# Perceiver layer: the context turned by VectorE in 32x32 blocks, its low parts by GpSimd, the query loads issued by SyncE

**Trace summary.** One profiled execution on the slowest core, in us unless ns is written; L12 is line 12 of the kernel. 1 busy time (PEld: TensorE's weight loads), 2 busy tenths in 40 slices (PEclk: granted clock), 3 DMA queues, 4 the chain that ended last, 5 costly groups with the idle time before them and its releaser, 6 DMA issues.

```text
span 1067.7 us, 25475 instructions
## 1 busy us (share of the span) xinstructions
PE 1043.5 (98%) x9059; PEld 955.9 (90%) x9060; DVE 634.3 (59%) x1665; ACT 477.1 (45%) x1129; POOL 238.8 (22%) x413
## 2 busy tenths in 40 slices
PE   9999999999999999999999999799999899999996
PEld 9999999999999999999999999677777688888885
DVE  6641266666666666666666667768888444454220
ACT  4321255555555555545555556532325154554331
POOL 2000212121212121212121211045354323222332
PEclk9999999999999999999999999999999999999998
DMA  9424577565656666565657666365438697577332
GB/s 340 148 80 143 185 244 205 161 198 168 192 171 188 179 181 181 179 184 175 189 172 199 227 170 196 104 225 97 105 92 250 150 338 235 145 257 248 81 77 38
DMA packets 78572, 189.47 MB, mean 177 GB/s; under 512 B 16480, under 2 KB 27104, under 8 KB 74368
## 3 DMA queue, kind: packets, MB, share of 16 engines
q1 hardware_dynamic: 64096, 154.15, 46.5%
q0 software_dynamic: 14368, 33.88, 13.1%
HBM read 148.66 MB, written 44.56 MB: 181 GB/s over the span
## 4 chain that ended last, share of the span: by engine, by line
PE 92%; DMA 2%; DVE 2%; issue 1%; POOL 1%; ACT 0%; POOLq 0%; SPq 0%; DVEq 0%; ACTq 0%
PE bank L1751 18%; PE bank L728 17%; PE bank L719 17%; PE bank L680 9%; PE bank L1589 8%; PE bank L767 6%; PE bank L711 5%; PE bank L786 4%; PE bank L856 3%; PE bank L1657 1%; DMA out_x<-x 1%; PE bank L1623 1%; PE bank L756 1%; PE bank L1666 1%; PE bank L1601 1%
## 5 line engine op out<-in xcount | busy, mean ns | idle before, releaser
L487 ACT ACTIVATE prob<-bank,nmax 128x257 f32<-128x257 f32 x256 | 121.8, 476 | 237.8 <-DVE nmax L635 237.8
L635 DVE TENSOR_REDUCE nmax<-bank 128x1 f32<-128x257 f32 x256 | 108.8, 425 | 153.9 <-PE bank L856 153.8
L728 PE MATMUL bank<-wkv_h,cT_h 128*128 128x256 f32 x512 | 154.5, 302 | 0.0
L719 PE MATMUL bank<-cT_h,wkv_h 128*128 128x256 f32 x512 | 154.3, 301 | 0.0
L728 PE MATMUL bank<-wkv_h,cT_l 128*128 128x256 f32 x512 | 144.6, 282 | 0.0
L719 PE MATMUL bank<-cT_h,wkv_l 128*128 128x256 f32 x512 | 144.3, 282 | 0.0
L728 PE MATMUL bank<-wkv_l,cT_h 128*128 128x256 f32 x512 | 144.1, 282 | 0.0
L719 PE MATMUL bank<-cT_l,wkv_h 128*128 128x256 f32 x512 | 144.0, 281 | 0.0
L382 POOL DMA_DIRECT2D qcat<-q_scratch x128 | 70.2, 555 | 271.5 <-PE bank L856 268.4
L1751 PE MATMUL bank<-w_h,rows_h 128*128 x272 | 108.7, 400 | 0.0
L1751 PE MATMUL bank<-w_l,rows_h 128*128 x272 | 107.3, 394 | 0.0
(11 more groups left out here) (223 smaller groups left out, 2387.2 us busy)
## 6 DMA issues: line engine op xcount, KB each, us to landing
kcat<-k_scratch SPq DMA_DIRECT2D x128, 258.0 KB, 4.2
cx<-in_context SPq DMA_DIRECT2D x32, 1024.0 KB, 7.1
raw<-in_expert_w SPq DMA_DIRECT2D x48, 512.0 KB, 7.0
qcat<-q_scratch POOLq DMA_DIRECT2D x128, 128.0 KB, 3.1
k_scratch<-kT_h SPq DMA_DIRECT2D x32, 258.0 KB, 2.4
k_scratch<-kT_l SPq DMA_DIRECT2D x32, 258.0 KB, 2.6
x_in<-in_x SPq DMA_DIRECT2D x16, 512.0 KB, 7.5
expert_raw<-in_expert_w SPq DMA_DIRECT2D x16, 512.0 KB, 7.7
```

The source lines that it names most:

```text
L487: act.activation(prob[1 - par][:, s, 0:SK], s_ps[s % 2][:, 0:SK], ACT.Exp, bias=nmax[:, 1 - par, s:s + 1], accum_out=sums[:, 1 - par, s:s ...
L635: dve.reduce_max(nmax[:, 1 - par, s:s + 1], s_ps[s % 2][:, 0:SK], AXX, negate=True).then_inc(max_done, 1)
L719: o = pe.matmul(k_ps[:, j * 256:(j + 1) * 256], wkv[w][:, k, j * P:(j + 1) * P], cT[t][:, b % 2, k, :], start=(j == 0 and k == 0 and n == ...
L728: o = pe.matmul(v_ps[:, a * KV:(a + 1) * KV], cT[t][:, b % 2, k, a * P:(a + 1) * P], wkv[w][:, k, KV:2 * KV], start=(a == 0 and k == 0 and ...
```

**Timings so far.**

| | us |
|---|---|
| median of 3 runs | 1069.52 |
| span of the profiled execution | 1067.7 |
| TensorE busy, whole span | 1043.5 |
| in 300 to 500 us: TensorE busy | 200.00 |
| VectorE busy | 134.60 |
| ScalarE busy | 104.80 |
| GpSimd busy | 34.03 |
| granted TensorE clock in that stretch | 1.00 |
| mean busy share of the 16 DMA engines in that stretch | 0.63 |

**Computes.**

```python
def xattn(query, ctx, Wq, Wk, Wv, Wo):       # B 32, sq 32, sk 257, dim 1024
    q = heads(query @ Wq, 32)                # 32 heads of 32
    k = repeat(heads(ctx @ Wk, 8), 4)        # Wk, Wv: 1024 x 256
    v = repeat(heads(ctx @ Wv, 8), 4)
    probs = softmax(einsum('bhqd,bhkd->bhqk', q, k) * 32 ** -0.5)
    return merge(einsum('bhqk,bhkd->bhqd', probs, v)) @ Wo
x = x + xattn(layernorm(x), ctx, Wq, Wk, Wv, Wo)
x = x + attn(layernorm(x), eta)
x = x + ffn(layernorm(x), gate_w, expert_w)
```

**Patch.** The context of a sample is loaded in four quarters of its 1024 columns: partitions 32q to 32q+31 get columns 256q to 256q+255 of eight rows each, so a piece of memory that lies together is 1 KB instead of 8 KB. VectorE turns one group of this tile (128 x 512 elements) with one instruction in 32x32 blocks, from SBUF to a new SBUF tile `cTr` of two buffers; the feature that a partition holds is thereby another than before, and the rows of the key and value weights and of the last context row are loaded in the same new order, in four transfers each. ScalarE writes the high part from `cTr`; GpSimd, no longer VectorE, subtracts to get the low part. The turns of TensorE are gone. The loads of `qcat` move from GpSimd's queue to SyncE's, ahead of the key stores of their step. Turns and high parts stand one or two slots earlier in the order of their engines.

```diff
+PB = 4
+QK = D // PB
+TB = 2 * P // 32
...
-        self.cx = self.at("cx", STAGE, [P, 2, 2, D])
+        self.cx = self.at("cx", STAGE, [P, 2, TB, QK])
...
-def context_rows(context, b):
-    return context[b:b + 1, 0:2 * P, :].rearrange("o (p a) n -> p (o a n)", a=2)
+def context_quarter(context, b, q):
+
+    return context[b, 0:2 * P, q * QK:(q + 1) * QK].rearrange("(i t) n -> i t n", t=TB)
+
+
+def weight_quarter(w, q):
+
+    return w[q * QK:(q + 1) * QK, :].rearrange("(c p) n -> p c n", p=32)
...
+        cTr = [sb("cTr0", [P, 2, 2 * P], F32), sh.at("cTr1", LOW1 + 4 * 4 * SKP + 32, [P, 2, 2 * P])]
...
-            sp.dma_start(cl[:, :], context[:, 2 * P, :]).then_inc(cl_loaded, 16)
+            for q in range(PB):
+                sp.dma_start(cl[:, :].rearrange("b (c q i) -> b c q i", q=PB, i=32)[:, :, q, :],
+                             context[:, 2 * P, q * QK:(q + 1) * QK].rearrange("b (c i) -> b c i", i=32)).then_inc(cl_loaded, 16)
             for n, w in enumerate((wk, wv)):
-                sp.dma_start(wkv_raw[:, :, n * KV:(n + 1) * KV], w.rearrange("(c p) n -> p c n", p=P)).then_inc(wkv_loaded[n], 16)
+                for q in range(PB):
+                    sp.dma_start(wkv_raw[q * 32:(q + 1) * 32, :, n * KV:(n + 1) * KV], weight_quarter(w, q)).then_inc(wkv_loaded[n], 16)
...
+            def load_rows(b):
+                for q in range(PB):
+                    sp.dma_start(cx[q * 32:(q + 1) * 32, b % 2, :, :], context_quarter(context, b, q)).then_inc(cx_loaded[b % 2], 16)
+
             for b in range(2):
-                sp.dma_start(cx[:, b, :, :].rearrange("p a n -> p (a n)"), context_rows(context, b)).then_inc(cx_loaded[b], 16)
+                load_rows(b)
...
-                    sp.wait_ge(cT_done, 4 * b + 4)
-                    sp.dma_start(cx[:, b % 2, :, :].rearrange("p a n -> p (a n)"), context_rows(context, b + 2)).then_inc(cx_loaded[b % 2], 16)
+                    sp.wait_ge(cx_turned, 4 * b + 4)
+                    load_rows(b + 2)
+
+            def load_qcat(b):
+                par, g = b % 2, b // GB
+                sp.wait_ge(q_stored[g % 2], 32 * (g // 2) + 32)
+                for c in range(4):
+                    sp.dma_start(qcat[c * DH:(c + 1) * DH, par, :, :].rearrange("d (g j) n -> d g (j n)", g=4).bitcast(F32),
+                                 q_dram[c // 2, b].rearrange("(g d) n -> d g n", g=4)).then_inc(qcat_loaded[par], 16)
...
                 load_context(b)
+                if b >= 2:
+                    sp.wait_ge(s_done, NG * (b - 1))
+                load_qcat(b)
                 sp.wait_ge(klast_ready, 2 * b + 2)
                 for part, ready in enumerate((kT_h_ready, kT_l_ready)):
                     sp.wait_ge(ready, b + 1)
                     sp.dma_start(k_dram[part, par], kT[part][:, par, :, :].rearrange("p j n -> p (j n)").bitcast(F32)).then_inc(k_stored[part], 16)
-                if b >= 2:
-                    sp.wait_ge(s_done, NG * (b - 1))
...
-            def load_qcat(b):
-                par, g = b % 2, b // GB
-                if b >= 2:
-                    pool.wait_ge(s_done, NG * (b - 1))
-                pool.wait_ge(q_stored[g % 2], 32 * (g // 2) + 32)
-                for c in range(4):
-                    pool.dma_start(qcat[c * DH:(c + 1) * DH, par, :, :].rearrange("d (g j) n -> d g (j n)", g=4).bitcast(F32),
-                                   q_dram[c // 2, b].rearrange("(g d) n -> d g n", g=4)).then_inc(qcat_loaded[par], 16)
+            def context_low(b, m):
+                pool.wait_ge(cT_h_ready, 4 * b + m + 1)
+                high, rest = (part[:, b % 2, 2 * m:2 * m + 2, :].rearrange("p a n -> p (a n)") for part in cT)
+                pool.tensor_tensor(rest, cTr[m % 2][:, :, :].rearrange("p a n -> p (a n)"), high.bitcast(F32), ALU.subtract).then_inc(cT_l_ready, 1)
...
             place_last_keys(0)
-            load_qcat(0)
-            for b in range(1, B):
-                place_last_keys(b)
-                load_vl(b - 1)
-                load_qcat(b)
+            for m in range(4):
+                context_low(0, m)
+            for b in range(B):
+                if b >= 1:
+                    place_last_keys(b)
+                if b + 1 < B:
+                    context_low(b + 1, 0)
+                if b >= 1:
+                    load_vl(b - 1)
+                if b + 1 < B:
+                    for m in range(1, 4):
+                        context_low(b + 1, m)
             load_vl(B - 1)
...
             def context_high(b, m):
                 if b >= 2:
                     act.wait_ge(v_done, b - 1)
-                act.wait_ge(cT_done, 4 * b + m + 1)
-                act.activation(cT[0][:, b % 2, 2 * m:2 * m + 2, :].rearrange("p a n -> p (a n)"), cT_ps[m % 2][:, :], ACT.Copy).then_inc(cT_h_ready, 1)
+                act.wait_ge(cx_turned, 4 * b + m + 1)
+                act.activation(cT[0][:, b % 2, 2 * m:2 * m + 2, :].rearrange("p a n -> p (a n)"),
+                               cTr[m % 2][:, :, :].rearrange("p a n -> p (a n)"), ACT.Copy).then_inc(cT_h_ready, 1)
...
-                    if next_one and s in (2, 4, 6):
-                        context_high(b + 1, s // 2)
-                    if s == 0 and 1 <= b and next_one:
-                        context_high(b + 1, 0)
+                    if next_one and s in (1, 3, 5):
+                        context_high(b + 1, s // 2 + 1)
+                    if s == 7 and b + 2 < B:
+                        context_high(b + 2, 0)
...
-            def context_low(b, m):
-                dve.wait_ge(cT_h_ready, 4 * b + m + 1)
-                high = cT[0][:, b % 2, 2 * m:2 * m + 2, :].rearrange("p a n -> p (a n)").bitcast(F32)
-                dve.tensor_tensor(cT[1][:, b % 2, 2 * m:2 * m + 2, :].rearrange("p a n -> p (a n)"), cT_ps[m % 2][:, :],
-                                  high, ALU.subtract).then_inc(cT_l_ready, 1)
+            def turn_context(b, m):
+
+                if m == 0:
+                    dve.wait_ge(cx_loaded[b % 2], 16 * PB * (b // 2) + 16 * PB)
+                if 4 * b + m >= 2:
+                    dve.wait_ge(cT_l_ready, 4 * b + m - 1)
+                dve.transpose(cTr[m % 2][:, :, :].rearrange("p j (t i) -> p t j i", i=32),
+                              cx[:, b % 2, :, 64 * m:64 * m + 64].rearrange("p t (j k) -> p t j k", k=32)).then_inc(cx_turned, 1)
...
             for m in range(4):
-                context_low(0, m)
-            context_low(1, 0)
+                turn_context(0, m)
+            turn_context(1, 0)
...
+                    if next_one and s in (0, 2, 4):
+                        turn_context(b + 1, s // 2 + 1)
+                    if s == 6 and b + 2 < B:
+                        turn_context(b + 2, 0)
                     if s == 0 and rest:
                         normalize(b - 2, NG - 1)
...
-            def turn_context(b, m):
-                if m == 0:
-                    pe.wait_ge(cx_loaded[b % 2], 16 * (b // 2) + 16)
-                if 4 * b + m >= 2:
-                    pe.wait_ge(cT_l_ready, 4 * b + m - 1)
-                for k in range(2 * m, 2 * m + 2):
-                    for a in range(2):
-                        n = (k % 2) * 2 + a
-                        o = pe.transpose(cT_ps[m % 2][:, n * P:(n + 1) * P], cx[:, b % 2, a, k * P:(k + 1) * P], ident[:, :])
-                o.then_inc(cT_done, 1)
...
-            for m in range(4):
-                turn_context(0, m)
             pe.wait_ge(q_l_ready, 8 * NQ)
             pe.wait_ge(wkv_l_ready, KC)
             pe.wait_ge(cT_l_ready, 2)
             for first in (True, False):
                 keys(0, 0, first)
             pe.wait_ge(cT_l_ready, 4)
-            turn_context(1, 0)
             for first in (True, False):
                 keys(0, 1, first)
 
...
-                    if s in (1, 3, 5) and next_one:
-                        turn_context(b + 1, s // 2 + 1)
-                    if s == 7 and b + 2 < B:
-                        turn_context(b + 2, 0)
                     project(b, s, False)
```

More of the change, by code:

```diff
@@ L228, in attend @@
         clT_ps, klT_ps, kvl_ps = banks[0][:, 0:KC * B], banks[0][:, KC * B:KC * B + 2 * B], banks[1][:, 0:P]
-        cT_ps, k_ps, v_ps, s_ps = banks[0:2], banks[2], banks[3], banks[4:6]
+        k_ps, v_ps, s_ps = banks[2], banks[3], banks[4:6]
         turn_ps, last_ps = banks[6][:, 0:2 * P], banks[6][0:NG, 2 * P:3 * P]
@@ L250, in attend @@
         wo_h_ready, wo_l_ready = sem("wo_h_ready"), sem("wo_l_ready")
-        cT_done, cT_h_ready, cT_l_ready = sem("cT_done"), sem("cT_h_ready"), sem("cT_l_ready")
+        cx_turned, cT_h_ready, cT_l_ready = sem("cx_turned"), sem("cT_h_ready"), sem("cT_l_ready")
         k_done, kT_h_ready, kT_l_ready, klast_ready = sem("k_done"), sem("kT_h_ready"), sem("kT_l_ready"), sem("klast_ready")
@@ L349, in _ @@
             load_wo(KC - 1)
-            sp.wait_ge(cT_done, 4 * B)
+            sp.wait_ge(cx_turned, 4 * B)
             for t in range(2):
@@ L425, in wkv_high @@
```

(8 more changed lines are left out.)

**Estimate beforehand.** The prediction took TensorE, without gaps in the batch loop, to bound the kernel: 1069.5 - 56 (turns removed) + 5 (given back) = 1018.5 us. It predicted 1019 us, range 1008 to 1042, faster 0.87.

**Outcome.** The edit saved 3.3% of the run time.

The changed kernel takes 1035.38 us (median of 4 runs, 1030.5 to 1037.42) against 1070.24 us in the same comparison: a ratio of 0.967, 95% interval 0.9641 to 0.970, so about 35 us faster. The profiled execution took 1035.94 us with a span of 1034.4 us.

A forecast was written before the change was run, and what follows sets the result against it.

The forecast's parts named there:

- the context turns have left TensorE: Batch loop: TensorE has no gaps; removing 32 batches x 4 groups x 0.44 us takes 56 us off the path.
- A sample without a stall: Batch loop: a batch of 17.58 us loses about 1.75 us and then takes some 15.8 us.
- VectorE and GpSimd keep up: Each batch: VectorE has 6.7 us for four block turns of 0.6 to 0.9; GpSimd's four subtractions, 5.4 us, stay hidden.
- the way to a slower kernel: Block turns of 2.5 us: VectorE needs 19.1 us a batch, kernel ends near 1118 us; slower given 0.09.
- 3 to 6 us given back: First batch's turn, high part and low part run in the open, plus short waits on fuller VectorE: 3 to 6 us.
- the context itself would land in time: Context loads in 1 KB pieces land later than 7.1 us, but are asked for most of a step ahead.

**Why the prediction was right in direction and too large in size.**

The prediction was 1019 us, with a range of 1008 to 1042 us and 0.87 for faster; the kernel took 1035.38 us, inside the range and towards its upper end. It gained 35 us where 51 were forecast.

**Main cause of the gain: the context turns have left TensorE, which had no gaps inside the loop.** Inside the loop this step was right, and its size too. A group of four turns held TensorE for 0.44 us, and 114 of the 128 groups lay between the first output product and the end of the loop, 50.2 us. That stretch went from 542.4 to 499.0 us. With the new kernel and the context loaded in one transfer again it took 493.4 us, a gain of 49.0; with the old kernel and only one of each four transposes, 503.8 us, a gain of 38.6, where three transposes of 0.11 us in each of the 114 groups come to 37.6. A sample without a stall takes 15.80 us, as forecast, after 17.58; the mean from 162.78 to 577.84 us was 15.96.

**VectorE and GpSimd keep up: right.** The forecast was 0.6 to 0.9 us for a block turn and 1.35 us for GpSimd's subtraction; they took 0.70 and 1.30 us. VectorE rose to 161 of 200 us and did not hold TensorE in the steady stretch, so the way to a slower kernel (turns of 2.5 us) did not come.

**The step that failed is the term "3 to 6 us given back".** It counted on 56 - 5 = 51 us. Between the two profiles the span fell by 33.3 us, where the turns of both stretches come to 56.4; so 23.1 us were given back, in three parts:

1. First samples, 14.7 us (8.5 later, where 6.2 of turns should have been saved). The prediction took the turns ahead of the first output product as time on the path. They were not: the old kernel with one of four transposes reached that product at 154.7 us, against 154.2. As soon as TensorE has less to do there, it waits for others: for the first low parts, and for the keys, which go to DRAM and back before the scores of their sample. Of the 14.7 us, 7.4 are waits for the keys of the first two samples (2.8 and 4.6 us, none before), 4.2 the longer wait for the first low parts (5.4 us instead of 1.2), and about 2.2 the slower clock behind that wait (48 key products took 7.89 us, 5.7 at the pace of the loop). The second sample's keys stand behind 2 MB of query stores, a context load and the second sample's query loads: they are stored from 143.22 us, reloaded only from 149.89, and TensorE waits 4.6 us. With the 2 MB stored later the reload began at 145.51, the wait was 0.9 us and the first output product came at 156.8 instead of 162.7 us. That is 5.9 of the 14.7 us; the other 8.8 stayed, with the wait of 5.4 us for the low parts among them. The prediction did name the chain of turn, high part and low part for this term, but not the keys and the clock. That GpSimd and not VectorE makes the first low parts is little of it: with VectorE making them the wait was still 4.9 us, the first scores came 1.2 us earlier and the wait at the second sample grew from 4.6 to 5.7 us.
2. The loop, 6.8 us. The prediction asked only whether the context itself would land in time, and it did: later than the 7.1 us of before was forecast, and each quarter landed after 6.8 us, the four being issued over 2.5 us. It did not ask what the new form of load does to the other traffic: the DMA engines went from 0.63 to 0.87 busy, and where three weight loads of the next stage are added (issued from 567.09 us on), keys come late near 590 us, TensorE waits 2.4 us and then runs at a lower granted clock (0.91 from 580 to 600 us): that sample took 21.03 us, 5.2 more than an undisturbed one. With one transfer over all 128 partitions the share was 0.70 and the loop took 493.4 instead of 499.0 us, 5.6 of the 6.8 us. The 1 KB pieces, which the prediction had in mind, are not the reason: with 8 KB pieces in four transfers of 32 partitions the share was still 0.83 and the stretch took 501.8 us. The two kernels with 8 KB pieces, in four transfers and in one, compute the same, and their totals differ as their loops do: 1025.96 and 1015.64 us, ratios to the kernel before of 0.9541 (0.9521 to 0.9562) and 0.9462 (0.9439 to 0.9485).
3. Behind the loop, 1.6 us, which no run explains.

By that rule a transfer over 32 partitions would go slower for the same bytes; the shares of 0.83 and 0.70 at about 200 GB/s, both in 8 KB pieces, agree. No run here tells the number of transfers from the partitions of each, nor from the longer time that SyncE spends issuing four (with 8 KB pieces some 1.7 us instead of 0.4), so the reason inside the chip stays open.

Also open is whether both losses can be had back together. With the last 2 MB of query stores issued behind the keys of samples 6 and 10, the first output product came 5.9 us earlier, but the kernel stayed at a ratio of 0.9674: in its profile the loop took 7.9 us more, for reasons that no run shows. No kernel with late stores and the context in one transfer was run, and the one transfer does not bring the features in the order that the block turns need.

**What to carry to other kernels.**

Work taken off a fully busy engine is worth its time only where that engine sets the pace; cut the span at a few marks and count the removed instructions in each part, since at the first passes of a loop a round trip through DRAM or the chain that makes the first operands may set it instead. When a load is recast so that another engine can do the work, weigh it by what it takes from the shared DMA engines, not by its own landing time: the load itself was never late here, the keys behind it were. And a stall that is mended by moving its transfers has to be looked for where they went.

**What was not expected of the hardware.**

VectorE's float32 scaling of the shares from SBUF to SBUF takes 0.35 us, but about 1.0 us when it starts while GpSimd subtracts. The timeline of the changed kernel, first GpSimd, then VectorE:

```profile
487.87 1.30 POOL L405 TENSOR_TENSOR cT_l<-cTr,cT_h 128x512 fp32r<-128x512 f32 x1 [3.55 <-ACT cT_h L471]
```

```profile
487.15 0.35 DVE L660 TENSOR_SCALAR prob<-prob,rsums 128x257 f32<-128x257 f32 x1
...
488.31 1.01 DVE L660 TENSOR_SCALAR prob<-prob,rsums 128x257 f32<-128x257 f32 x1
```

It ends at 489.32 us, 0.15 us behind GpSimd's 489.17. So it is throughout: 60 of the 256 scalings start inside such a subtraction, and every one of them ends 0.14 to 0.16 us behind its end. Over the span its mean went from 359 to 505 ns, 37 us of VectorE in all, which TensorE did not feel in the steady stretch. The Trainium skill's page "SBUF — State Buffer", section "Who interferes with whom", says that such an instruction of VectorE and one of GpSimd that reads SBUF can claim the same pair of ports, and that the one that comes second then waits for the other's end; the trace agrees.

TensorE's clock fell to half (0.50 from 116 to 120 us, the level of 1.2 GHz) behind a wait of 5.4 us, from 112.8 to 118.2 us, in which the engine did nothing; in the kernel before it waited 1.2 us at the same place, between two groups of turns, and the clock stayed at 1.00. With one of four transposes it waited 1.9 and then 0.3 us there, and the clock was 0.60 from 116 to 120 us. Behind the wait of 5.4 us the next 48 key products took 7.89 us, where 0.71 us for six, the pace of the loop, would make 5.7.
